# The GAT stage of a graph network: running sums stored and gathered, row moments by pairs, one addition moved to GpSimd

### What is the reference?

```python
def _gat_head(x, src, dst, Wh, ah, n_nodes):
    hid = Wh.shape[1]
    h = x @ Wh
    a1, a2 = (ah[0, :hid], ah[0, hid:])
    s = (h @ a1)[src] + (h @ a2)[dst]
    e = jnp.exp(-jax.nn.leaky_relu(s, ALPHA))
    rowsum = jax.ops.segment_sum(e, src, num_segments=n_nodes)
    hp = jax.ops.segment_sum(e[:, None] * h[dst], src, num_segments=n_nodes)
    hp = hp / rowsum[:, None]
    return jax.nn.elu(hp)          # 4 heads, joined; then elu once more
x = _layernorm(x + gat(x), axis=-1)
```

### What was edited?

- Each tile's running sum goes to a new table in memory, stored by SyncE. The leading run of each partition was picked up from every tile by a DVE operation; now its row is gathered from the table once, after the last store.
- The moments of two tiles are taken by one `bn_stats` over interleaved columns (one tile's at even places, the other's at odd), and its sums are used without the aggregate. Logarithm, exponential, and the negated mean, now on DVE, are for two tiles too.
- The last residual addition runs on GpSimd.
- The source score is scaled from PSUM in the addition itself, without the clamp through a minimum and a maximum.
- Lags and rings follow: `v` has 8 slots, and the later steps stand one to three tiles further back.

Declarations of tiles and semaphores are left out.

```diff
     def gather(self, out, table, index, sem):
         self.pool.indirect_dma_start(out, None, table, bass.IndirectOffsetOnAxis(index, 0)).then_inc(sem, 16)
+    def gather_within(self, out, table, index, sem):
...
+        self.pool.indirect_dma_start(out, None, table, bass.IndirectOffsetOnAxis(index, 0),
+                                     bounds_check=self.bound, oob_is_err=False).then_inc(sem, 16)
...
-    acc, lead = ph.sb("acc", [P, RING, F + H1]), ph.sb("lead", [P, F + H1])
+    acc, lead_all = ph.sb("acc", [P, RING, F + H1]), ph.sb("lead", [128, F + H1])
+    lead = rows_of(lead_all)
...
-    ex, el, v, out = (ph.sb(n, [P, RING, F]) for n in ("ex", "el", "v", "out"))
...
+    ex, el, out, v = (ph.sb(n, [P, k, F]) for n, k in (("ex", RING), ("el", RING), ("out", RING), ("v", LONG)))
...
+    PAIR = 2
...
+    place_i, place, place_e = ph.sb("place_i", [128, T], I32), ph.sb("place", [P, T]), ph.sb("place_end", [P, T])
+    seen, at_end, lead_ix = ph.sb("seen", [P, 1]), ph.sb("at_end", [P, 1]), ph.sb("lead_index", [128, 1], I32)
+    def both(at):
+        return slice(at.slot(RING) - at.slot(PAIR), at.slot(RING) - at.slot(PAIR) + 2)
+    def both_long(at):
+        return slice(at.slot(LONG) - at.slot(PAIR), at.slot(LONG) - at.slot(PAIR) + 2)
+    def pairs_only(step):
+        return lambda at: step(at) if at.slot(PAIR) == 1 or at.is_lead else None
...
+            pool.iota(place_i[:, :], [[P, T]], base=0, channel_multiplier=1).then_inc(s_place, 1)
...
+            kept = Rows(ph, pool, T * P)
...
-            run_unrolled(pool, [(11, put_both), (0, fetch)], T + 1, LONG)
+            def fetch_lead(at):
+                if not at.is_lead:
+                    return
+                pool.wait_ge(s_start, 1)
+                for k in range(RING):
+                    pool.wait_ge(s_ka[k], 32 * (T // RING))
+                kept.gather_within(lead_all[:, :], env["A"].rearrange("t p f -> (t p) f"), lead_ix[:, :], s_seen)
+            def residual3(at):
+                s, l = at.slot(RING), at.slot(LONG)
+                pool.wait_ge(s_el, at.count(1, 1))
+                wait(pool, s_out, at.count(1, 1 - LONG))
+                pool.tensor_tensor(v[:, l, :], el[:, s, :], x3[:, l, :], ALU.add).then_inc(s_v, 1)
+            run_unrolled(pool, [(12, put_both), (14, residual3), (4, fetch_lead), (0, fetch)], T + 1, LONG)
...
-            run_stages(sp, [(0, keep_out)], T + 1)
+            def keep_acc(at):
+                if at.is_lead:
+                    return
+                s = at.slot(RING)
+                sp.wait_ge(s_acc, at.count(1, 1))
+                for a, n in CUTS:
+                    sp.dma_start(env["A"][at.col, a:a + n, :].rearrange("o p f -> (o p) f"), acc[a:a + n, s, :]).then_inc(s_ka[s], 16)
+            run_stages(sp, [(12, keep_out), (0, keep_acc)], T + 1)
...
+                wait(pe, s_sc0, at.count(1, -1))
...
-            run_stages(pe, [(2, carry_over), (7, product), (6, turn_x3), (1, project), (0, turn_rows)], T + 1, **stages)
+            run_stages(pe, [(2, carry_over), (8, product), (7, turn_x3), (1, project), (0, turn_rows)], T + 1, **stages)
...
+            @pairs_only
+            def rsqrt2(at):
+                p = both(at)
+                act.wait_ge(s_q, at.uses(PAIR, 2, 2))
+                wait(act, s_nm, at.uses(PAIR, 1, 1 - RING // PAIR))
+                ch = Chain(act, ca, at.uses(PAIR, 2))
+                rsqrt(act, ch, r[:, p, :], lnq[:, p, :], q[:, p, :])
+                act.sem_inc(s_r, 1)
+            @pairs_only
+            def rsqrt3(at):
+                p = both(at)
+                act.wait_ge(s_q3, at.uses(PAIR, 1, 1))
+                wait(act, s_nm3, at.uses(PAIR, 1, 1 - RING // PAIR))
+                ch = Chain(act, cb, at.uses(PAIR, 2))
+                rsqrt(act, ch, r3[:, p, :], lnq3[:, p, :], q3[:, p, :])
+                act.sem_inc(s_r3, 1)
             def norm2(at):
                 s, l = at.slot(RING), at.slot(LONG)
-                act.wait_ge(s_q, at.count(3, 3))
-                ch = Chain(act, ca, at.count(3))
-                rsqrt(act, ch, r[:, s, :], lnq[:, s, :], q[:, s, :])
-                ch.step(act.activation(nm[:, s, :], r[:, s, :], ACT.Copy, scale=neg[:, s, :]))
+                act.wait_ge(s_nm, at.uses(PAIR, 1, 1))
...
             def norm_out(at):
-                normalise(act, cb, at, s_q3, q3, lnq3, r3, neg3, nm3, v, out, s_wo, s_out, landed=32)
-            run_stages(act, [(2 + AHEAD, weights), (3 + AHEAD, exps1), (8 + AHEAD, exps3), (3 + AHEAD, exps2),
-                             (6 + AHEAD, copy_x3), (5 + AHEAD, norm2), (AHEAD, copy_rows), (11 + AHEAD, norm_out)],
+                s = at.slot(RING)
+                act.wait_ge(s_nm3, at.uses(PAIR, 1, 1))
+                wait(act, s_wo[s], at.uses(RING, 32))
+                act.activation(out[:, s, :], v[:, at.slot(LONG), :], ACT.Identity, bias=nm3[:, s, :], scale=r3[:, s, :]).then_inc(s_out, 1)
+            run_stages(act, [(2 + AHEAD, weights), (3 + AHEAD, exps1), (9 + AHEAD, exps3), (3 + AHEAD, exps2),
+                             (7 + AHEAD, copy_x3), (4 + AHEAD, rsqrt2), (6 + AHEAD, norm2), (AHEAD, copy_rows),
+                             (12 + AHEAD, rsqrt3), (14 + AHEAD, norm_out)],
...
         def _(dve):
             dve.memset(acc[:, RING - 1, :], 0.0).then_inc(s_init, 1)
-            dve.memset(lead[:, :], 0.0).then_inc(s_init, 1)
+            dve.memset(lead_all[:, :], 0.0).then_inc(s_init, 1)
+            dve.memset(lead_ix[:, :], DROP).then_inc(s_init, 1)
...
-            dve.wait_ge(s_init, 2)
+            dve.wait_ge(s_init, 3)
+            dve.wait_ge(s_place, 1)
+            dve.tensor_copy(place[:, :], place_i[0:P, :]).then_inc(s_place, 1)
+            dve.tensor_reduce(seen[:, :], meta["lead_end"][:, :], mybir.AxisListType.X, ALU.add).then_inc(s_place, 1)
+            dve.wait_ge(s_place, 3)
+            dve.tensor_tensor(place_e[:, :], place[:, :], meta["lead_end"][:, :], ALU.mult).then_inc(s_place, 1)
+            dve.tensor_scalar(seen[:, :], seen[:, :], -float(DROP), float(DROP), ALU.mult, ALU.add).then_inc(s_place, 1)
+            dve.wait_ge(s_place, 5)
+            dve.tensor_reduce(at_end[:, :], place_e[:, :], mybir.AxisListType.X, ALU.add).then_inc(s_place, 1)
+            dve.wait_ge(s_place, 6)
+            dve.tensor_tensor(lead_ix[0:P, :], at_end[:, :], seen[:, :], ALU.add).then_inc(s_start, 1)
...
-                dve.tensor_scalar(low[:, s, n:HW], hp[:, b, n:HW], xs[:, l, F:F + 1], 0.0, ALU.mult, ALU.min).then_inc(s_low, 1)
...
             def projections(at):
                 s, b = at.slot(RING), at.slot(2)
-                dve.wait_ge(s_low, at.count(2, 2))
+                dve.wait_ge(s_low, at.count(1, 1))
...
-                dve.scalar_tensor_tensor(out=hg[:, s, n:HW], in0=hp[:, b, n:HW], scalar=xs[:, l, F:F + 1], in1=low[:, s, n:HW],
-                                         op0=ALU.mult, op1=ALU.max).then_inc(s_hs, 1)
...
             def scores(at):
                 s = at.slot(RING)
                 dve.wait_ge(s_hg, at.count(1, 1))
-                dve.wait_ge(s_hs, at.count(1, 1))
...
-                dve.tensor_tensor(sc[:, s, 0, :], hg[:, s, F:F + H1], hg[:, s, F + H1:HW], ALU.add).then_inc(s_sc0, 1)
+                dve.scalar_tensor_tensor(out=sc[:, s, 0, :], in0=hp[:, at.slot(2), F + H1:HW], scalar=xs[:, at.slot(LONG), F:F + 1],
+                                         in1=hg[:, s, F:F + H1], op0=ALU.mult, op1=ALU.add).then_inc(s_sc0, 1)
...
+                wait(dve, s_ka[s], at.uses(RING, 32))
...
-                    dve.wait_ge(s_lead, T)
+                    dve.wait_ge(s_seen, 16)
...
-                wait(dve, s_lead, at.count(1, 1 - RING))
...
-            @edges_only
-            def keep_lead(at):
-                s = at.slot(RING)
-                dve.wait_ge(s_acc, at.count(1, 1))
-                wait(dve, s_lead, at.count(1))
-                dve.scalar_tensor_tensor(out=lead[:, :], in0=acc[:, s, :], scalar=meta["lead_end"][:, at.col],
-                                         in1=lead[:, :], op0=ALU.mult, op1=ALU.add).then_inc(s_lead, 1)
...
-            stats, aggregate, _ = row_moments(dve, u, s_u, st, s_st, mv, s_mv, q, neg, s_q, s_x3, s_hold, 3)
+            @pairs_only
+            def stats(at):
+                p = both(at)
+                dve.wait_ge(s_u, at.count(1, 1))
+                wait(dve, s_nm, at.uses(PAIR, 1, 1 - RING // PAIR))
+                dve.bn_stats(st[:, p, :].rearrange("p j n -> p (j n)"), u[:, p, :].rearrange("p j f -> p f j")).then_inc(s_st, 1)
+            @pairs_only
             def variances(at):
-                s = at.slot(RING)
-                dve.wait_ge(s_mv, at.count(1, 1))
-                wait(dve, s_x3, at.count(1, 1 - RING))
-                dve.tensor_scalar(q[:, s, 0:1], mv[:, s, 1:2], EPS, None, ALU.add).then_inc(s_q, 1)
-                dve.tensor_scalar(q[:, s, 1:2], mv[:, s, 1:2], 1.0 + EPS, EPS * EPS, ALU.mult, ALU.add).then_inc(s_q, 1)
```

(62 more changed lines are left out.)

### What did one profiled run look like?

How to read it: one execution, slowest core, us unless ns; L and a number is a source line. 1 busy time by engine, 2 the same in 40 slices (tenths; PEclk the granted TensorE clock), 3 DMA queues, 4 the chain that set the end, 5 groups by cost and what they waited for, 6 DMA issues and landing times. The chain is left out here.

```text
span 4230.7 us, 89278 instructions
## 1 busy us (share of the span) xinstructions
PE 3230.3 (76%) x17532; PEld 2573.2 (61%) x17532; DVE 3073.6 (73%) x10677; ACT 2563.0 (61%) x6036; POOL 2387.4 (56%) x2527
## 2 busy tenths in 40 slices
PE   4899954554999999799999677667598858840787
PEld 2699952222788888677777555455388835530565
DVE  7888854444565665688888699999877788830998
ACT  0577742222566666688888587878777736630576
POOL 0255537776334434588888755555365436656465
PEclk9999975555999999899999888887799979975899
DMA  2588842232444444899999433333344347753343
GB/s 73 157 236 236 236 133 90 93 94 80 146 160 159 165 164 161 257 319 318 318 316 319 149 99 100 99 99 100 95 132 125 108 122 230 232 162 95 110 137 110
DMA packets 334415, 691.09 MB, mean 163 GB/s; under 512 B 69671, under 2 KB 179426, under 8 KB 334265
## 3 DMA queue, kind: packets, MB, share of 16 engines
q1 hardware_dynamic: 266697, 524.97, 39.4%
q0 software_dynamic: 67568, 164.67, 12.8%
HBM read 356.09 MB, written 344.69 MB: 166 GB/s over the span
## 5 line engine op out<-in xcount | busy, mean ns | idle before, releaser
L1131 POOL TENSOR_TENSOR mlp_r_parts<-mlp_r,mlp_r_parts 128x500 fp32r<-128x500 f32 x200 | 254.0, 1270 | 405.3 <-ACT mlp_r_parts L1117 396.9
L1270 PE MATMUL nodes_xp<-w_self,nodes_x3T 128*125 128x256 f32 x1600 | 415.4, 389 | 43.6 <-DVE nodes_elu L1371 42.3
L825 PE MATMUL gram<-gin_both,gin_am 125*128 125x257 f32 x404 | 204.2, 660 | 203.8 <-DVE gin_both L808 203.8
L1270 PEld LDWEIGHTS nodes_xp<-w_self,nodes_x3T 128*125 128x125 f32 x1600 | 268.8, 188 | 106.9 <-ACT nodes_x3T L1311 38.7
L1156 DVE BATCH_NORM_STATS2 mlp_stats<-mlp_y 128x500 f32 (+1 forms) x200 | 136.2, 681 | 253.0 <-ACT mlp_y L1107 253.0
L1070 PE MATMUL mlp_y<-mlp_hT,mlp_w 128*128 128x500 f32 x1200 | 296.5, 396 | 1.6 <-DVE mlp_hT L1150 0.8
L825 PEld LDWEIGHTS gram<-gin_both,gin_am 125*128 125x128 f32 x404 | 117.2, 320 | 290.8 <-issue 272.2
L1070 PE MATMUL mlp_y<-mlp_r_parts,mlp_w 128*128 128x500 f32 x1200 | 287.3, 388 | 0.8 <-ACT mlp_y L1107 0.8
L583 PE MATMUL gram<-rank_xc 125*128 125x257 f32 (+1 forms) x1600 | 279.1, 328 | 0.0
L184 POOL DMA_INDIRECT by_src<-rank_recs,rank_place x100 | 98.0, 980 | 311.5 <-DVE rank_recs L523 311.1
L583 PEld LDWEIGHTS gram<-rank_xc 125*128 125x128 f32 x1600 | 249.3, 191 | 22.4
(11 more groups left out here) (456 smaller groups left out, 11173.0 us busy)
## 6 DMA issues: line engine op xcount, KB each, us to landing
B<-mlp_y SPq DMA_DIRECT2D x100, 500.0 KB
nodes_y<-B SPq DMA_DIRECT2D x100, 500.0 KB
B<-nodes_u SPq DMA_DIRECT2D x100, 462.0 KB
rank_xin<-x SPq DMA_DIRECT2D x100, 448.0 KB
B<-rank_xc SPq DMA_DIRECT2D x100, 448.0 KB
mlp_h<-B SPq DMA_DIRECT2D x100, 448.0 KB
nodes_x<-x SPq DMA_DIRECT2D x100, 448.0 KB
out<-nodes_out SPq DMA_DIRECT2D x100, 448.0 KB
```

The costliest lines, as they stand in the source:

```text
L825: mm = pe.matmul(gram[:, m, 0:F + 1], am[:, s, 128 * m:128 * m + 128], both[:, s, 0:F + 1], start=False, stop=True, skip_group_check=True)
L1131: pool.tensor_tensor(rp[:, s, 1, m, :], r[:, s, m, :], rp[:, s, 0, m, :], ALU.subtract).then_inc(s_rp, 1)
L1270: pe.matmul(xp[:, b, j, :], x3T[:, s, k, P * j:P * j + P], w_self[:, k, 0:F], start=(k == 0), stop=False)
```

### How long did it take before?

| what | value |
| --- | --- |
| time, median of 3 (range) | 4242.39 us (4241.73 to 4248.06) |
| profiled execution: its time, its span | 4233.51 us, 4230.7 us |
| GAT stage, first to last of its work in the trace | about 2394 to 3054 us |
| busy in 2750 to 2900 us: DVE, ACT, PE, POOL | 139.70, 119.63, 104.99, 76.27 us |
| granted clock of PE there, DMA share, GB/s | 0.81, 0.32, 99 |
| transfers issued by GpSimd, mean: source rows, target rows, write | 1250, 989, 1032 ns |

### Did it help?

Run time stayed within half a per cent, up by 0.17%.

The changed kernel took 4250.24 us (median of 20 runs, 4243.34 to 4259.97) against 4242.74 us before in the same comparison: ratio 1.0017, 95% interval 1.0011 to 1.0024. It is slower by some 7 us, where 47 us less were forecast.

A forecast was written before the change was run, and what follows sets the result against it. DVE limits the GAT stage until the loop through ScalarE's roots binds at 5.55 us per tile; the stage saves 40 + 11 = 51 us, the ends cost about 10, giving 4202; predicted 4195 us, range 4130 to 4228.

The forecast's parts named there:

- DVE as the limit of the stage: GAT stage: DVE drops about 1.5 us per tile, gets back about 0.25, and would need 4.7 us per tile.
- The loop through the roots: GAT stage: ScalarE's late square roots, 3.2 us of work behind them and 3.6 of DVE make 11.1 us per pair.
- GpSimd takes the last addition: GAT stage: with the residual on top of 3.3 us of transfers, GpSimd needs some 4.6 us per tile, under DVE's 4.7.
- the turns of DVE's loop: GAT stage: of each 3.2 us DVE idles at its loop's turn, some 1.2 are hidden in its wait for ScalarE.
- About 10 us at the ends: Ends of the GAT stage: set-up, the gather waiting for the last store, and the deeper pipeline cost about 10 us.
- The rival: GAT stage: strided moments at twice the price, late GpSimd and stores push pairs past 12.8 us: 4265 us; slower 0.08.

### Why was the prediction wrong?

**What holds the time up.** The main cause is the place of two steps in ScalarE's list. ScalarE works through its list in order, and the roots for a pair of tiles (the logarithm and exponential that give the inverse square root of the variances) stand amid it. They wait for variances that DVE makes only late in the same step, and all that stands behind them, the next attention weights too, comes late for DVE. With nothing but these two root steps moved to the end of the list the kernel took 4153.33 us, 2.0% less than before and 93 us less than with the change as made. With those of the first norm alone moved it took 4191.44 us, 56 us less; with those of the second alone 4244.16 us, no gain. So DVE had less work and stood still instead, for 46.1 us of 400. This loop was forecast; what was not is that GpSimd's addition makes it longer.

**DVE as the limit of the stage, 1.5 us per tile removed and 0.25 given back.** The forecast was that DVE, kept free of waits, would need 4.7 us per tile. Right in kind and nearly in size. With the roots moved and the last addition on DVE (0.34 us) a tile takes 5.135 us, which leaves about 4.8.

**The loop through the roots, 11.1 us per pair.** The forecast was that ScalarE's late roots and DVE's operations behind them would hold each other to 11.1 us for two tiles. The mechanism is there, and ScalarE's part, from the roots to the next weights, took the 3.2 us forecast. The whole was 0.5 us too low: where GpSimd's addition does not meet the residual, and the running sum takes only 0.55 to 0.58 us, the pair takes 6.75 + 4.85 = 11.6 us. Over 50 pairs that is some 25 us.

**The step that failed: GpSimd takes the last addition and stays under 4.7 us, so it costs nothing.** GpSimd was indeed no limit (4.0 us busy per tile of 6.1), but the sum asked only for its own time and not what it does to DVE. With it, DVE's residual and running sum take 640 and 637 ns on average in place of 476 and 477, and a single one up to 1.0 us. In steady state (the 25th to the 88th interval) eight tiles took 49.85 us (four pairs of 12.5), against 46.4 us by the forecast (5.55 per tile, and 2.0 for the turn of the loop). With the addition back on DVE alone the kernel took 4223.89 us, ratio 0.9961: both operations fell back to 479 and 484 ns, and over the same intervals eight tiles took 48.0 us including that addition. That run gained 24 us and, by an estimate, had to carry the addition on the loop in every second tile (0.34 us, 50 times, 17 us), so the missing term is worth some 40 us. With the 25 us of the loop, 16 us the other way for the turns below and 4 us at the ends, the sum by these estimates goes from 4202 to 4255, against 4250 measured; 4195 had taken off 7 more.

The price could have been read before the change. In the last stage of the kernel before, GpSimd multiplies two 125x256 tiles while DVE takes an operation of the residual's kind, and in 4000 to 4180 us that one took 0.83 us in 50 cases beside the multiplication and 0.41 in 16 without:

```profile
4099.96 0.88 POOL L2372 TENSOR_TENSOR self_t<-self_xd,self_loop 125x256 f32<-125x256 f32 x1
4100.28 0.83 DVE L2496 SCALAR_TENSOR_TENSOR self_ex<-self_ex,self_quo 125x256 f32<-125x256 f32 x1
```

The Trainium skill, page "SBUF — State Buffer", section "Who interferes with whom", has a rule that bears on it: a DVE instruction with two inputs in SBUF contends with a GpSimd instruction that reads SBUF, since its second input comes through the shared read interface. The trace agrees for the long operations that the addition meets: the residual and the running sum, with both tensors in SBUF, grow by 160 ns on average, while the one that reads the projection from PSUM and its minimum from SBUF stays at 471 ns (476 before). The other long operations with two tensors in SBUF hardly overlap the addition and keep their length. Two tensors are not the only condition: the short operation ahead of the reciprocals reads one tensor, in SBUF, and took 0.29 us in place of 0.15 in the 12 cases between 2500 and 2900 us with the addition beside it. A pass for the moments, also on one tensor in SBUF, kept its 0.69 us beside it. That the second to issue waits out the whole other instruction, as the same page says under "Summary: rules for kernel authors", is not seen so clearly: additions of about 0.9 us lengthen a long operation by up to 0.5 us, but GpSimd's spans are rough.

**Of the turns of DVE's loop, 3.2 us each, 1.2 are hidden.** The loop body is eight tiles, and before the change DVE stood idle for 3.2 us once in each. Too little was taken as hidden, which errs in the other direction: after the change no interval shows such a turn. Before, one in eight was 9.4 us in place of 5.95 and another 6.3. This made up for 16 us (8 x 2.0) of the addition's cost.

**About 10 us at the ends.** The forecast gave this for the set-up, the gather that waits for the last store, and the deeper pipeline. Measured 14.0 us behind the last sum, and about half a microsecond at the start. The tile view and the timeline give the part of the gather: the 101st sum starts 11.4 us after the hundredth, against 4.5 us before, and ahead of it stands

```profile
3031.39 1.06 POOL L184 DMA_INDIRECT gat_lead<-A,gat_lead_index  x1 [5.10 <-DMA A<-gat_acc]
...
3034.46 0.43 DVE L1765 TENSOR_TENSOR gat_acc<-gat_cps,gat_lead 125x260 f32<-125x260 f32 x1 [6.42 <-DMA gat_lead<-A,gat_lead_index]
```

GpSimd waits 5.10 us for the last store, and DVE 6.42 us for the gather: 7 us of the 14. The other 7 us lie behind it, where the steps follow each other two to three tiles later than before; they were not tested by themselves.

**The rival, over 12.8 us per pair for 4265 us.** It joined strided moments at twice the price with a late GpSimd and late stores. The price did not come: 695 ns for two tiles against two of 421. The kernel before had the same pass over two tiles in its stage for nodes without edges, at 704 ns:

```profile
L1346 DVE BATCH_NORM_STATS2 nodes_stats<-nodes_v x200: 694/704/718, 1745.7 to 2382.5; 125x6 f32<-125x512 f32 x100
```

Pairs of 12.8 us did come, where the additions meet the residual, but by the hold-up and not by a late answer of GpSimd. The time, 4250 us, lies between it and the forecast.

The range reached 4228, 33 us above the forecast time. The hold-up alone, some 40 us, is more than that room.

### What carries over to other kernels?

When two tiles share one operation, its producer is ready only once per pair and late in the step: look up where its reader stands in the other engine's list, and what stands behind it there. A reader that must wait belongs at the end of the list; putting it a step later instead was not tried. An addition moved from DVE to GpSimd is free only if the operations of DVE that run beside it keep their length; here those with two tensors in SBUF did not. Price it by what they gain, not by GpSimd's idle time, and look for a stage of the kernel before in which two such operations already meet. The operation ahead of which an engine is seen to wait names the last link of the loop, and the wait of the other engine in the same loop shows which link to move.

### What was not expected of the hardware?

- GpSimd's addition of 125x256 (0.87 to 0.92 us) costs DVE about what the addition itself would: with the roots last, 5.136 us per tile with it on GpSimd and 5.135 us on DVE.
- DVE's loop turn cost 3.2 us of idle and 0.36 us in another interval, eight times, with 28 operations per tile; with 18.5 or 19.5 per tile nothing of that size is seen, not even with the roots last, where DVE is busy 98.6% of the time. Fewer instructions in the body go with it, but no run changed their number alone, so the cause stays open. It is worth about 28 us (8 x 3.5). What is left is 0.3 us once in eight tiles at the head of DVE's list, plainest with only the first norm's roots last:

```profile
2613.16 0.16 DVE L1856 SCALAR_TENSOR_TENSOR gat_nm<-gat_r,gat_st 125x2 f32<-125x2 f32 x1 [0.30 <-issue]
...
2658.47 0.16 DVE L1856 SCALAR_TENSOR_TENSOR gat_nm<-gat_r,gat_st 125x2 f32<-125x2 f32 x1 [0.29 <-issue]
```

- One pass over interleaved columns of two tiles, each column 256 elements from its neighbour, took 687 to 698 ns, no more than a pass of 128x500 in a row elsewhere (681 ns) would suggest.
